# The output product of an attention in three rounded passes, and later in the order

### What is the reference?

```python
def attention(h, wq, wk, wv, wo):
    ...
    attn = jax.nn.softmax(scores, axis=-1)
    out = jnp.einsum('bhqk,bhkd->bhqd', attn, v)
    out = out.transpose(0, 2, 1, 3).reshape(b, s, NH * D)
    return out @ wo
```

### What does the change do?

`wo` and the scaled heads are split into a high part (rounded, by ScalarE) and a low part (the rest, by VectorE), and a group of rows becomes twelve rounded passes. GpSimd multiplies in place in `outT` and no longer waits for the rows of the pair before. `wo` comes in two halves through the space of `scales`, and is split in four pieces at the start of the first four units of pair 0. The four groups of rows move from units 2, 3, 4, 7 to units 3, 4, 5, 7, and the steps "parts 0" and "parts 1" come into units 0 and 2. Two small tiles of the later stages are allocated later. The core of the diff:

```diff
-        wo = sb("wo", [P, KT, D])
+        wo = [sb(f"wo_{n}", [P, KT, D], F32R) for n in ("high", "low")]
...
-        scaledT = sb("scaledT", [P, 2, 2, S])
+        scaledT = [sb(f"scaledT_{n}", [P, 2, 2, S], F32R) for n in ("high", "low")]
+        wo_raw = scales[:].rearrange("p a m q -> p (a m q)").rearrange("p (k n) -> p k n", n=D)
...
-            ["score 0", "turn 0", "turn 1", "score 1", "score 2", "proj qa1", "turn 2", "turn 3", "score 3",
+            ["score 0", "turn 0", "turn 1", "score 1", "score 2", "proj qa1", "turn 2", "parts 0", "turn 3", "score 3",
              "mix 0", "mix 1", "mix 2", "mix 3"],
             ["score 0", "turn 0", "turn 1", "score 1", "score 2", "score 3", "turn 2", "proj qb1", "mix 0", "mix 1", "mix 2"],
-            ["turn 0", "score 0", "score 1", "score 2", "score 3", "turn 1", "rows 0", "mix 0", "mix 1"],
-            ["invert 0", "turn 0", "inverse 0", "score 0", "score 1", "rows 1", "score 2", "score 3", "mix 0"],
-            ["score 0", "rows 2", "score 1", "turn 0", "turn 1", "proj k", "score 2", "turn 2", "turn 3", "score 3", "proj qa0",
+            ["turn 0", "score 0", "score 1", "score 2", "score 3", "turn 1", "parts 1", "mix 0", "mix 1"],
+            ["invert 0", "turn 0", "inverse 0", "score 0", "score 1", "rows 0", "score 2", "score 3", "mix 0"],
+            ["score 0", "rows 1", "score 1", "turn 0", "turn 1", "proj k", "score 2", "turn 2", "turn 3", "score 3", "proj qa0",
              "mix 0", "mix 1", "mix 2", "mix 3"],
-            ["turn 0", "turn 1", "score 0", "score 1", "score 2", "score 3", "turn 2", "proj qb0", "mix 0", "mix 1", "mix 2"],
+            ["turn 0", "turn 1", "score 0", "score 1", "rows 2", "score 2", "score 3", "turn 2", "proj qb0", "mix 0", "mix 1", "mix 2"],
...
                 for x in range(2 * 2):
-                    last = pe.matmul(ps[:, PROJ, 0:D], scaledT[:, x // 2, x % 2, u * P:(u + 1) * P],
-                                     wo[:, bass.ds((t - 1) % PAIRS * 4 + x, 1), :].rearrange("p k n -> p (k n)"),
-                                     start=(x == 0), stop=(x == 3))
+                    for i, j in PASSES:
+                        last = pe.matmul(ps[:, PROJ, 0:D], scaledT[i][:, x // 2, x % 2, u * P:(u + 1) * P],
+                                         wo[j][:, bass.ds((t - 1) % PAIRS * 4 + x, 1), :].rearrange("p k n -> p (k n)"),
+                                         start=((x, i, j) == (0, 0, 0)), stop=((x, i, j) == (3, *PASSES[-1])))
...
+            def high_wo(piece):
+
+                act.wait_ge(wo_loaded, 16 * (piece // 2 + 1))
+                act.copy(wo[0][:, piece * 4:piece * 4 + 4, :], wo_raw[:, piece % 2 * 4:piece % 2 * 4 + 4, :]).then_inc(wo_high, 1)
+
+            def high_scaled(t, par):
+
+                at_least(act, multiplied[par], t, 1, 0)
+                at_least(act, parts_free, t, 1, 0)
+                act.copy(scaledT[0][:, par], outT[:, par]).then_inc(scaled_high[par], 1)
...
+            high_scaled(ALL, 0)
+            high_scaled(ALL, 1)
...
-                at_least(pool, rows_in_psum, t, UNITS, 0)
                 pool.sem_inc(pool_passed, 1)
-                pool.tensor_tensor(scaledT[:, par], outT[:, par], scales[:, par], ALU.mult).then_inc(scaled[par], 1)
+                pool.tensor_tensor(outT[:, par], outT[:, par], scales[:, par], ALU.mult).then_inc(multiplied[par], 1)
...
+            def low_scaled(t, par):
+
+                at_least(dve, scaled_high[par], t, 1, 0)
+                dve.tensor_tensor(scaledT[1][:, par], outT[:, par], scaledT[0][:, par].bitcast(F32), ALU.subtract).then_inc(scaled[par], 1)
...
+            low_scaled(ALL, 0)
+            low_scaled(ALL, 1)
```

More of the change, by code:

```diff
@@ L730, in attention @@
         consts_loaded = sem("consts_loaded")
+        wo_loaded = sem("wo_loaded")
         w_loaded = {x: sem(f"{x}_loaded") for x in WEIGHTS}
@@ L751, in attention @@
         scales_loaded = [sem("scales_loaded0"), sem("scales_loaded1")]
+        multiplied = [sem("multiplied0"), sem("multiplied1")]
+        scaled_high = [sem("scaled_high0"), sem("scaled_high1")]
         scaled = [sem("scaled0"), sem("scaled1")]
+        parts_free = sem("parts_free")
+        wo_high = sem("wo_high_ready")
+        wo_split = sem("wo_split")
         rows_in_psum = sem("rows_in_psum")
@@ L797, in skipped @@
             what, which = use
-            return what == "rows" and is_first(t) or what == "proj" and is_last(t) and which not in ("qa1", "qb1")
+            return what in ("rows", "parts") and is_first(t) or what == "proj" and is_last(t) and which not in ("qa1", "qb1")
         def steps(t, o):
@@ L831, in spread @@
                 at_least(sp, inverse_stored, t, 32, 16 * par + 16)
-                at_least(sp, scaled[par], t, 1, 0)
+                at_least(sp, multiplied[par], t, 1, 0)
                 rows = dram["row_scales"][par].rearrange("(u m a) q -> a m u q", m=2, a=2)
@@ L848, in pair, with load_wo @@
                 spread(t, 1)
+            def load_wo(half):
+                sp.dma_start(wo_raw, dram["wo"].rearrange("(k p) n -> p k n", p=P)[:, half * KT // 2:(half + 1) * KT // 2]).then_inc(wo_loaded, 16)
             for x in WEIGHTS:
@@ L852, in _ @@
             sp.dma_start(causal[:], dram["causal"]).then_inc(consts_loaded, 16)
-            sp.dma_start(wo[:], dram["wo"].rearrange("(k p) n -> p k n", p=P)).then_inc(consts_loaded, 16)
+            load_wo(0)
             for x in WEIGHTS:
@@ L856, in _ @@
                 load(x, 1)
+            sp.wait_ge(wo_split, 2)
+            load_wo(1)
+            sp.wait_ge(wo_split, 4)
             pair(0)
@@ L965, in _ @@
                 score(0, 0, h)
-            pe.wait_ge(consts_loaded, 32)
             over_pairs(pe, lambda t: [unit(t, o) for o in range(2 * UNITS)])
@@ L998, in exponential @@
                                scale=-1.0, accum_out=total[:, par, u * GR + h:u * GR + h + 1]).then_inc(exp_done, 1)
+            def high_wo(piece):
[5 more added lines that the diff above has]
+                act.copy(scaledT[0][:, par], outT[:, par]).then_inc(scaled_high[par], 1)
             def unit(t, o):
                 par, u = o // UNITS, o % UNITS
+                if is_first(t) and o < 4:
+                    high_wo(o)
                 for what, j in steps(t, o):
                     n = FIRST[u] + j if isinstance(j, int) else 0
-                    if what == "turn" and n % 2:
+                    if what == "parts":
+                        high_scaled(t, j)
+                    elif what == "turn" and n % 2:
                         at_least(act, turned_in_psum, t, 2 * TURNS, par * TURNS + n + 1)
@@ L1083, in scale @@
                 at_least(pool, mixed_taken, t, 8, 4 * par + 4)
-                at_least(pool, rows_in_psum, t, UNITS, 0)
                 pool.sem_inc(pool_passed, 1)
-                pool.tensor_tensor(scaledT[:, par], outT[:, par], scales[:, par], ALU.mult).then_inc(scaled[par], 1)
-                at_least(pool, scaled[par], t, 1, 1)
+                pool.tensor_tensor(outT[:, par], outT[:, par], scales[:, par], ALU.mult).then_inc(multiplied[par], 1)
+                at_least(pool, multiplied[par], t, 1, 1)
                 pool.sem_inc(pool_passed, 1)
@@ L1115, in _ @@
         def _(dve):
-            dve.wait_ge(consts_loaded, 32)
+            dve.sem_inc(parts_free, 1)
+            dve.wait_ge(consts_loaded, 16)
             dve.wait_ge(cleared, 1)
@@ L1133, in add_rows, with low_wo @@
                 dve.tensor_tensor(rows, rows, ps[:, PROJ, 0:D], ALU.add).then_inc(rows_added, 1)
+                if u == UNITS - 1:
+                    dve.sem_inc(parts_free, 1)
+            def low_wo(piece):
+                mine = slice(piece * 4, piece * 4 + 4)
+                dve.wait_ge(wo_high, piece + 1)
+                dve.tensor_tensor(wo[1][:, mine, :], wo_raw[:, piece % 2 * 4:piece % 2 * 4 + 4, :], wo[0][:, mine, :].bitcast(F32), ALU.subtract).then_inc(wo_split, 1)
+            def low_scaled(t, par):
+                at_least(dve, scaled_high[par], t, 1, 0)
+                dve.tensor_tensor(scaledT[1][:, par], outT[:, par], scaledT[0][:, par].bitcast(F32), ALU.subtract).then_inc(scaled[par], 1)
             def unit(t, o):
                 par, u = o // UNITS, o % UNITS
+                if is_first(t) and o < 4:
+                    low_wo(o)
                 for what, j in steps(t, o):
                     n = FIRST[u] + j if isinstance(j, int) else 0
-                    if what == "score":
+                    if what == "parts":
+                        low_scaled(t, j)
+                    elif what == "score":
                         largest(t, o + 1, j)
@@ L1839, in program @@
             shift=sb("shift1", [P, B, TS]),
-            block_expert=sb("block_expert", [P, NBLK], I32),
-            block_region=sb("block_region", [P, NBLK], I32),
         )
@@ L1847, in program @@
         with ExitStack() as late:
+            for name in ("block_expert", "block_region"):
```

(1 more changed line is left out.)

### What does the profiler show before the change?

One profiled execution on the slowest core, in us unless ns is written; L12 is line 12 of the kernel. 1 busy time (PEld: TensorE's weight loads), 2 busy tenths in 40 slices (PEclk: granted clock), 3 DMA queues, 4 the chain that ended last, 5 costly groups with the idle time before them and its releaser, 6 DMA issues. The chain is left out here.

```text
span 1420.3 us, 29510 instructions
## 1 busy us (share of the span) xinstructions
PE 1270.0 (89%) x8588; PEld 1056.7 (74%) x8588; DVE 808.9 (57%) x2229; ACT 847.6 (60%) x2166; POOL 695.3 (49%) x706
## 2 busy tenths in 40 slices
PE   6965999999999999999999997524999999999990
PEld 3644777777777777777777775424999999999990
DVE  5672555555555454555555553345777777777753
ACT  4563766666666666656666663404666666666653
POOL 4626776767676767676767671071222222222210
PEclk9987999999999999999999998656999999999995
DMA  9913111110111110111010100245676776666624
GB/s 281 292 55 111 39 46 38 37 52 30 41 34 52 30 47 27 52 30 52 22 52 30 37 23 24 66 160 192 206 209 208 211 208 210 211 210 208 210 51 126
DMA packets 131621, 149.88 MB, mean 106 GB/s; under 512 B 7936, under 2 KB 118016, under 8 KB 131584
## 3 DMA queue, kind: packets, MB, share of 16 engines
q1 hardware_dynamic: 123424, 139.18, 31.0%
q0 software_dynamic: 8160, 10.26, 4.2%
HBM read 117.27 MB, written 32.15 MB: 105 GB/s over the span
## 5 line engine op out<-in xcount | busy, mean ns | idle before, releaser
L1126 DVE CUSTOM_DVE_ANT_0 ps<-ps,causal 128x256 f32<-128x256 f32 (+3 forms) x512 | 246.8, 510 | 217.3 <-PE ps L910 209.5
L997 ACT ACTIVATE probs<-ps,shift 128x256 f32<-128x256 f32 (+3 forms) x512 | 266.7, 528 | 136.3 <-DVE shift L1126 128.9
L1568 PE MATMUL ps<-rowsT_high,w_high 128*128 128x256 f32 x736 | 210.3, 286 | 4.5 <-DVE w_low L1690 4.5
L1568 PE MATMUL ps<-rowsT_high,w_low 128*128 128x256 f32 x736 | 208.1, 283 | 0.0
L1568 PE MATMUL ps<-rowsT_low,w_high 128*128 128x256 f32 x736 | 207.7, 282 | 0.0
L1670 POOL DMA_INDIRECT sum_rows<-result,token x46 | 71.8, 1561 | 275.5 <-ACT result L1630 268.5
L909 PE MATMUL ps<-k_high,q_parts 128*128 128x256 f32 (+3 forms) x512 | 182.5, 370 | 4.7 <-POOL q_parts L1075 4.7
L932 PE MATMUL ps<-ident,probs 128*128 128x128 f32 x1280 | 181.6, 276 | 1.0 <-ACT probs L997 0.7
L1690 DVE TENSOR_TENSOR w_low<-w_raw,w_high 128x512 fp32r<-128x512 f32 x276 | 180.5, 683 | 0.0
L942 PE MATMUL ps<-probsT,v 128*64 128x256 f32 x1280 | 166.9, 389 | 0.9 <-DVE probsT L1143 0.5
L932 PEld LDWEIGHTS ps<-ident,probs 128*128 128x128 f32 x1280 | 144.3, 141 | 27.4 <-issue 18.9
(11 more groups left out here) (188 smaller groups left out, 2696.2 us busy)
## 6 DMA issues: line engine op xcount, KB each, us to landing
w_raw<-in_w SPq DMA_DIRECT2D x69, 1024.0 KB, 5.0
slot_rows<-zeros SPq DMA_DIRECT2D x10, 1677.0 KB, 19.0
scales<-row_scales SPq DMA_DIRECT2D x128, 128.0 KB, 3.1
wq_raw<-in_wq SPq DMA_DIRECT2D x32, 256.0 KB, 2.6
rows<-slot_rows SPq DMA_DIRECT2D x23, 258.0 KB, 4.5
wkv_raw<-in_wkv SPq DMA_DIRECT2D x16, 256.0 KB, 2.7
x<-in_x SPq DMA_DIRECT2D x4, 512.0 KB, 6.6
wo<-in_wo SPq DMA_DIRECT2D x1, 2048.0 KB, 9.8
```

The lines of the kernel that those rows point to most:

```text
L997: act.activation(probs[:, u % 2, h, 0:n], ps[:, SCORES + h, 0:n], ACT.Exp, bias=shift[:, u % 2, h:h + 1], scale=-1.0, accum_out=total[:, p ...
L1126: dve.tensor_tensor_reduce(bank, bank, causal[:, S - n:S], -float(HD) ** -0.5, -NEG, ALU.add, ALU.min, shift[:, u % 2, h:h + 1]).then_inc( ...
L1568: last = pe.matmul(ps[:, UP + m % 4, at:at + BLK], parts[x][a][:, par, c, m * P:(m + 1) * P], rowsT[b][:, par, c * BLK:(c + 1) * BLK], sta ...
```

### What were the times without the change?

| what | value |
|---|---|
| median of 3 runs | 1421.93 us (1420.78 to 1426.76) |
| the profiled execution: its time, its span | 1422.13 us, 1420.3 us |
| PE, busy share of the span | 89% |
| ACT, DVE, POOL, busy share | 60%, 57%, 49% |
| 630 to 730 us (in the attention's loop): PE, ACT, DVE, POOL busy | 99.26, 64.81, 52.94, 71.21 us |
| 630 to 730 us: granted TensorE clock | 1.00 |
| 880 to 920 us (after the loop): PE busy, granted clock | 22.49 us, 0.63 |
| DVE waiting for PE before the maxima, 130 to 880 us | 190.3 us in 159 waits |
| POOL waiting for PE's rows before scaling, 130 to 880 us | 52.3 us in 15 waits |

### What did the forecast say?

The prediction took TensorE, issued in order, to bound the attention. It set 8 to 15 us over the loop, 3 us for wo in the first pair, and 2.5 less 2 us at the end; it forecast 1433 us, from 1410 to 1448.

### Faster or slower?

The kernel now needs 3.6% more time.

The changed kernel took 1474.67 us (median of 4 runs, 1473.42 to 1476.54) against 1422.43 us before, a ratio of 1.0363 with a 95% interval of 1.0337 to 1.0390. It is slower by 52 us.

What follows compares the result with a forecast made beforehand.

Steps and rivals of the forecast that it cites:

- Slower, by a wait before the inverse: Third unit: the subtraction ends near 426.6 us, before the reciprocal; TensorE arrives near 425.1 and waits some 1.9 us; slower 0.57.
- The passes save 0.3 us a group: Rows groups on TensorE: twelve rounded passes take 1.4 us instead of 1.72, at most 20 us less over 64 groups.
- The first unit loses about 1 us: First unit: the fourth score's maximum and exponential slip by about 2 us, of which about 1 us should reach TensorE.
- Part of it absorbed by waits that are there already: net about 0.5 to 1 us: Each pair: existing waits absorb part of the loss, leaving net 0.5 to 1 us, or 8 to 15 us over the loop.
- The gain of 1.2 us and the losses of 2 to 3 us: Each pair: the passes gain 1.2 us, and the added work loses about 2 to 3 us.
- The clock: Loop over the pairs: the prediction has no term for a fall of TensorE's clock.
- The split of wo "adds about 3 us": First pair: splitting wo there adds about 3 us.
- The end of the loop: At the end: the split adds 2.5 us and the shorter rows give back about 2 us.
- the two slips that were forecast in the loop: In the loop: TensorE waits some 1.9 us in the third unit and loses about 1 us in the first.
- The gain that was meant, up to 20 us over 64 groups: Rows groups on TensorE: twelve rounded passes save 0.3 us a group, at most 20 us over 64 groups.

### Why the time came out 52 us longer, and where the prediction was right and wrong

The main cause of the measured outcome is the place of one instruction. VectorE's subtraction for the low part of the scaled heads of the second key head stands ahead of the reciprocal of the softmax sums. TensorE stands idle 1.99 us a pair before it can turn the inverse, and in about every second pair the granted clock then falls to about half for some 3.5 us (0.53 and 0.62 over two stretches of 2 us), which costs 1.5 us more. With this subtraction behind the reciprocal and nothing else changed the kernel took 1450.1 us in place of 1474.7; with the first rows also put behind the scores, so that nothing waits for it there, 1436.7 us, and a pair took 46.85 us against 46.83 in the kernel before. So 38 of the 52 us come from where this work and the first rows stand, with all of it still done. Of these, 12 us are the clock's: with the wait left and filled by transposes that nobody reads, the kernel took 1462.3 us and the granted clock in the loop was 1.00 in place of 0.98. Part of the other 26 us may come from the fact that the moved subtraction is also out of GpSimd's way (1.28 us for 2.01); no run parts this from the order. The Trainium skill, page "TensorE: Matmul & The Clock Gate", Part 1, says that the gate goes by how busy TensorE has been lately and looks in windows that run free of the program. The run with the filled wait agrees with the first; equal waits of 2.0 us, of which some are followed by half clock and some are not, fit the second, which no run tests.

Second comes the split of wo in pair 0, 9.0 us: with the split ahead of the loop (and half of wo left out) pair 0 took 49.9 us in place of 56.9, against 47.9 before, and the kernel 1470.1 us. The other order of the rows cost nothing: the kernel before with that order alone took 1423.1 us against 1421.6, within its uncertainty.

Point by point:

- **Slower, by a wait before the inverse: right.** The prediction said that TensorE would wait some 1.9 us in unit 3; it waited 1.99. That the figure is so near is in part luck: the subtraction took 2.01 us and not 1.3, while the cast took 1.06 us and not 1.2, TensorE turned the inverse 0.2 us after the subtraction's end where the forecast had 0.4, and it came to its wait 0.1 us later than forecast.
- **The passes save 0.3 us a group: right.** Twelve take 1.42 us where the plain product took 1.72.
- **The first unit loses about 1 us: right.** Unit 0 grew from 7.33 to 8.23 us, of which unit 1 gave back 0.34.
- **"Part of it absorbed by waits that are there already: net about 0.5 to 1 us": wrong.** This is the first step that failed. A pair without any fall of the clock had 2.0 us more (48.85 for 46.83). Apart from the 0.34 us in unit 1 nothing was absorbed: from 180 to 830 us the trace of the kernel before names only 3.1 us of TensorE's waits, 0.2 us a pair, all at the rows, so there was no old wait to absorb a new one. The gain of 1.2 us and the losses of 2 to 3 us should simply have been added.
- **The clock: missed.** The prediction took the clock of the loop as given at 1.00. Waits of 2.0 us, and in pair 1 of 1.3 us, in a stream that had none were followed by a fall in eight pairs, 12 us over the kernel (the kernel with the wait filled took 12.4 us less). The row for the stretch behind the loop, a granted clock of 0.63 with TensorE busy 22.5 of 40 us, was there to warn of it.
- **The split of wo "adds about 3 us": mis-sized.** It was 9.0 us, 7.8 of them in units 1 to 3, because each of the four casts and subtractions stands at the head of a unit, ahead of maxima, exponentials and copies that TensorE needs. TensorE's longest waits there were 1.77, 1.86 and 1.96 us.
- **The end of the loop: slightly off.** 2.7 us were lost behind it, where 0.5 was the sum.

So the direction and the two slips that were forecast in the loop stood, and the size did not. The prediction's own terms add up to 11.5 to 18.5 us, so its 1433 us, 11 us above the kernel before, lay just below their lower end. The profiled execution is 53.7 us longer, and that is 15 pairs at 2.0 us (30 us, where the forecast had 8 to 15), the clock in eight pairs (12 us, for which it had nothing), pair 0 (9.0 us for 3) and the end (2.7 us for 0.5).

The gain that was meant, up to 20 us over 64 groups, is there in the distance between the records and is not seen in the time. Even with both subtractions moved out of TensorE's way and the first rows later, a pair took 46.6 to 47.1 us and the kernel 1433.2 us. TensorE then waited 0.5 us in most pairs for GpSimd's split of the queries.

### What carries over to other kernels?

When an engine that others wait for gets a new piece of work, look at what stands right behind it in its order, not at how busy the engine is: VectorE was busy half of the time, and 2.0 us of work ahead of a reciprocal of 0.25 us cost more than the whole change could bring. Put the piece behind the small result that TensorE needs next, and put what consumes the piece as late as it can stand. Don't book a new wait against old ones unless the trace names an old wait at that very place, and price a wait of TensorE with the clock that may follow it. Try work that is done once where its engines already stand idle, as here ahead of the loop, where VectorE waited 19 us. All these moves together were not run, and none of the kernels came below the kernel before.

### What did the runs show of the hardware?

Behind a wait of 2.0 us in an otherwise full stream TensorE's granted clock fell from 1.00 to about half in 7 of 13 equal pairs. The length of the wait alone did not decide it: behind 1.33 us in pair 1 it fell, behind 1.34 us in pair 1 of the kernel with the split ahead of the loop it did not, and neither did it with one subtraction moved, where the waits were 1.85 us in pair 1 and 1.06 us in most others and the granted clock from 180 to 830 us was 1.00. Sixteen transposes a pair whose result nobody reads lengthened no pair, and the kernel with them took 12.4 us less.

VectorE and GpSimd held each other up. The subtraction over two SBUF tensors of 128x1024 took 1.23 us in half of its calls and 2.01 us in most of the others, in which GpSimd was already 0.34 us into a subtraction of its own; GpSimd's cast of wkv, which came while VectorE's subtraction was running, took 1.15 us where it had taken 0.61 in the kernel before. It went both ways in unit 0 too: GpSimd's cast of the queries, at which VectorE's first subtraction ran, took 1.6 us in place of 0.61. These two groups are all the calls of VectorE's subtraction and of GpSimd's cast of wkv in the changed kernel, minimum, median and maximum in ns:

```profile
L1177 DVE TENSOR_TENSOR scaledT_low<-outT,scaledT_high x32: 1224/1255/2029, 189.7 to 929.6; 128x1024 fp32r<-128x1024 f32 x32
...
L1074 POOL CAST wkv_high<-wkv_raw x16: 609/1146/1147, 111.8 to 848.6; 128x512 fp32r<-128x512 f32 x16
```

The 0.78 us that the second subtraction lost lie within TensorE's wait of 1.99 us. The Trainium skill, page "SBUF — State Buffer", section "SBUF: two separate sides", says that the two engines take a shared pair of ports by an exclusive lock for a whole instruction, a VectorE instruction with two SBUF inputs among them, and that the other one is blocked and not slowed. The trace agrees, to within 0.15 us: GpSimd's subtraction ran from 399.87 to 401.13, VectorE's began at 400.21 and ended at 402.22, that is 1.1 us after it, where it takes 1.23 alone; GpSimd's cast of 401.54 ended at 402.69, 0.5 us after VectorE's, where it takes 0.61 alone. That this overlap alone costs its 0.78 us a pair was not run apart from the rest.
